# A stencil and a masked attention pool on one core: neighbours added by GpSimd from the loaded tile, squares and sides added by VectorE in PSUM, carries moved to ScalarE

### What is the reference?

```python
# step 1, a stencil on the 2048 x 512 plane with reflected edges; zX, zY, zR one number per batch entry
x = x + zX*(left + right - 2*x) + zY*(above + below - 2*x) + zR*x*(1 - x)
# step 2, hidden = x
scores = tanh(hidden @ W1 + b1) @ v             # W1 is 512 x 128, v has 128 entries
mask by prompt type: prefix (l <= j), postfix (l >= j) or all but l == j
p = softmax(where(mask, scores, -1e30));  pooled = (p @ hidden) / count(mask)
x = x + pooled
```

### Which lines change?

It does the following.

- GpSimd adds the neighbours from the loaded tile itself; the scaled copy `xs` is gone, and so is GpSimd's adding of the square. GpSimd also takes pair 0.
- ScalarE squares without scaling; the factor -zR goes into a VectorE pass that adds the square to PSUM, and zX into a second pass that adds the sides and writes `X1`. An inside pair so takes two VectorE passes of one kind, pair 0 as well.
- All carries go from VectorE to ScalarE, as do three short copies of the opening (`columns`).
- Pairs 1 and 3 use `U` as their PSUM home (`home`), all others `xps`; `gone(p)` counts the pairs that must be evicted before the home of pair p is free.
- The three tridiagonal matrices are built one after the other in the opening, with their first half in PSUM.
- The first W1 product is made in two halves of 256 columns, ahead of the loop, and the first scores wait for the flag of `decision`.
- In a step, TensorE takes the stencil before the scores; VectorE evicts pairs 2k+4 and 2k+5; pair 2's load goes ahead of the load of W1; there are six warm-up products (`WARM`) in place of four at the start.

```diff
-WARM = 4
+WARM = 6
...
-        xs = sb("xs", [P, 2, 2, D])
+        XT = sb("XT", [P, S])[:, :]
...
-        zall, col, total, tall = sps[:, 256:262], sps[:, 262:264], U[:, 0, 0:1], U[:, 0, 1:3]
+        zall, col, total, tall = sps[:, 256:262], sps[:, 262:264], sps[:, 264:265], sps[:, 265:267]
...
+        def home(p):
+            return U if p in (1, 3) else xps
+
+        def gone(p):
+            return {1: 0, 2: 1, 3: 2}.get(p, p)
...
-                    sp.wait_ge(s_xs, q + 1)
+                    sp.wait_ge(s_lr, q + 1)
                     if q in ASIDE:
                         sp.wait_ge(s_ux, aside(q))
                     else:
                         sp.wait_ge(s_sq, inside(q))
                         sp.wait_ge(s_A, inside(q))
-                    if p == XS:
-                        sp.wait_ge(s_st0, 1)
...
             load(0)
             load(1)
+            load(2)
             sp.dma_start(W1s[:, :, :], W1.rearrange("(c p) a -> p c a", p=P)).then_inc(s_w, 16)
-            for p in range(2, 2 * XS - 1):
+            for p in range(3, 2 * XS - 1):
                 load(p)
...
+            def squared(p):
+                w = len(tiles_of(p))
                 for h in range(w):
                     x_there(act, p, h)
                 if p >= 3:
-                    act.wait_ge(s_lr, p - 2)
-                act.wait_ge(s_z, 1)
-                to = tps[:, :, :] if p == 0 else xs[:, p % 2, 0:w, :]
...
+                    act.wait_ge(s_ev, p - 2)
+                nc.scalar.activation(sq[:, p % 3, 0:w, :], xin[:, p % XS, 0:w, :], ACT.Square).then_inc(s_sq, 1)
...
             def factor_of_x(p):
                 n = kind(p)
-                act.wait_ge(s_ev, p)
+                for h in range(2):
+                    x_there(act, p, h)
+                act.wait_ge(s_ev, gone(p))
                 act.wait_ge(s_tri, 2)
-                nc.scalar.activation(xps[:, :, :], xin[:, p % XS, :, :], ACT.Identity,
+                nc.scalar.activation(home(p)[:, :, :], xin[:, p % XS, :, :], ACT.Identity,
                                      bias=cdia[:, n:n + 1], scale=nzR[:, n:n + 1]).then_inc(s_u, 1)
...
-                    act.wait_ge(s_h, k - 1)
+                    act.wait_ge(s_h, k)
...
             def carry(j):
                 at, to = carried(j)
                 act.wait_ge(s_U, j + 1)
+                act.wait_ge(s_T, to + 1)
                 nc.scalar.activation(X1[at:at + 1, to, :], bank(j)[0:1, :], ACT.Copy).then_inc(s_cz, 1)
...
+            def columns():
+                act.wait_ge(s_col, 1)
+                nc.scalar.activation(vb[:, :], col, ACT.Copy).then_inc(s_vb, 1)
+                nc.scalar.activation(vabs[:, :], col[:, 0:1], ACT.Abs).then_inc(s_vabs, 1)
+                act.wait_ge(s_ti, 16)
+                nc.scalar.activation(tfrow[:, :], ti[:, :], ACT.Copy).then_inc(s_tf, 1)
+
+            squared(0)
+            squared(1)
+            columns()
+            squared(2)
             for i in (0, 1):
                 keep_x1T(i)
-            square_scaled(2)
+            factor_of_x(3)
             for i in (2, 3):
                 keep_x1T(i)
-            x_scaled(3)
+            squared(4)
             for k in range(KG):
-                if 2 * k + 3 in ASIDE:
-                    factor_of_x(2 * k + 3)
-                if 2 * k + 4 < PAIRS:
-                    x_scaled(2 * k + 4)
-                    squares(2 * k + 4)
+                j = GB * (k - 1)
                 if k == KG - 1:
                     keep_x1T(LAST)
                 tanh(k)
                 if k + 1 < KG:
-                    if 2 * k + 5 < PAIRS:
-                        x_scaled(2 * k + 5)
                     for i in group(k + 1)[0:2]:
                         keep_x1T(i)
                 else:
                     tanh_last()
+                if k >= 1:
+                    carry(j)
+                    carry(j + 1)
+                if 2 * k + 6 < PAIRS:
+                    squared(2 * k + 6)
                 exp(k)
                 if k + 1 < KG:
                     for i in group(k + 1)[2:4]:
                         keep_x1T(i)
                 else:
                     exp_last()
+                if 2 * k + 5 in ASIDE:
+                    factor_of_x(2 * k + 5)
+                if k >= 1:
+                    carry(j + 2)
+                    carry(j + 3)
                 weights(k)
             weights_last()
...
-                pool.wait_ge(s_xs, p + 1)
-                if p >= 4:
+                src, to = xin[:, p % XS, 0:w, :], lr[:, p % 3, 0:w, :]
+                for h in range(w):
+                    x_there(pool, p, h)
+                if p >= 3:
                     pool.wait_ge(s_ev, p - 2)
                 pool.tensor_tensor(to[:, :, 0:D:D - 1], src[:, :, 1:D - 1:D - 3], src[:, :, 1:D - 1:D - 3], ALU.add)
                 pool.tensor_tensor(to[:, :, 1:D - 1], src[:, :, 0:D - 2], src[:, :, 2:D], ALU.add).then_inc(s_lr, 1)
...
             def above_below(p):
                 m = aside(p)
                 pool.wait_ge(s_near[m % 2], near_loaded(p))
-                if p - 3 > 0:
-                    pool.wait_ge(s_loc, inside(p - 3) - 1)
-                else:
-                    pool.wait_ge(s_st0, 1)
+                pool.wait_ge(s_ev, p - 2)
                 pool.tensor_tensor(sq[:, p % 3, :, :], near[:, m % 2, 0, :, :], near[:, m % 2, 1, :, :], ALU.add).then_inc(s_ud, 1)
...
-                else:
-                    add_square(p)
...
-            for p in range(1, 4):
+            for p in range(5):
                 local(p)
             for k in range(KG):
-                if 2 * k + 4 < PAIRS:
-                    local(2 * k + 4)
                 if 2 * k + 5 < PAIRS:
                     local(2 * k + 5)
                 sums(k)
+                if 2 * k + 6 < PAIRS:
+                    local(2 * k + 6)
...
             def tridiagonal(n):
-                link(vec.tensor_scalar(tri[:, n, :], ident[:, :], cdia[:, n:n + 1], None, ALU.mult))
-                vec.scalar_tensor_tensor(out=tri[:, n, :], in0=offd[:, :], scalar=z[:, 1, n:n + 1], in1=tri[:, n, :],
+                by = U[:, 0, n * P:(n + 1) * P]
+                link(vec.tensor_scalar(by, ident[:, :], cdia[:, n:n + 1], None, ALU.mult))
+                vec.scalar_tensor_tensor(out=tri[:, n, :], in0=offd[:, :], scalar=z[:, 1, n:n + 1], in1=by,
                                          op0=ALU.mult, op1=ALU.add).then_inc(s_tri, 1)
...
             def evict(p):
+                w, n, to = len(tiles_of(p)), kind(p), home(p)[:, 0:len(tiles_of(p)), :]
                 if p in ASIDE:
-                    return evict_aside(p)
-                w = len(tiles_of(p))
-                dve.wait_ge(s_A, inside(p))
-                dve.wait_ge(s_loc, inside(p) - 1)
-                vec.tensor_tensor(X1[:, 2 * p:2 * p + w, :], xps[:, 0:w, :], lr[:, p % 3, 0:w, :], ALU.add).then_inc(s_ev, 1)
...
+                    m = aside(p)
+                    dve.wait_ge(s_u, m)
+                    vec.tensor_tensor(to, to, xin[:, p % XS, :, :], ALU.mult).then_inc(s_ux, 1)
+                    dve.wait_ge(s_ux, m)
+                    dve.wait_ge(s_ud, m)
+                    vec.scalar_tensor_tensor(out=to, in0=sq[:, p % 3, :, :], scalar=z[:, 1, n:n + 1], in1=to,
+                                             op0=ALU.mult, op1=ALU.add).then_inc(s_vert, 1)
+                    dve.wait_ge(s_vert, m)
+                else:
+                    m = inside(p)
+                    dve.wait_ge(s_A, m)
+                    dve.wait_ge(s_sq, m)
+                    vec.scalar_tensor_tensor(out=to, in0=sq[:, p % 3, 0:w, :], scalar=nzR[:, n:n + 1], in1=to,
+                                             op0=ALU.mult, op1=ALU.add).then_inc(s_sqd, 1)
+                    dve.wait_ge(s_sqd, m)
+                dve.wait_ge(s_lr, p + 1)
+                vec.scalar_tensor_tensor(out=X1[:, 2 * p:2 * p + w, :], in0=lr[:, p % 3, 0:w, :], scalar=z[:, 0, n:n + 1], in1=to,
+                                         op0=ALU.mult, op1=ALU.add).then_inc(s_ev, 1)
...
-                if LAST - GB <= j < LAST:
-                    dve.wait_ge(s_cz, j - (LAST - GB) + 1)
+                if j < LAST:
+                    dve.wait_ge(s_cz, j + 1)
                 vec.scalar_tensor_tensor(out=outs[:, j % OS, :], in0=bank(j), scalar=fac[:, i:i + 1], in1=X1[:, i, :],
                                          op0=ALU.mult, op1=ALU.add).then_inc(s_o, 1)
 
             def middle(j):
-                for m in (0, 1):
-                    carry(j + m)
-                    output(j + m)
+                output(j)
+                output(j + 1)
...
             settings()
             constants()
             tridiagonal(0)
-            first_pair()
-            columns()
-            tokens()
+            tridiagonal(1)
+            tridiagonal(2)
+            evict(0)
             evict(1)
+            evict(2)
             biases()
+            evict(3)
             decision()
```

(93 more changed lines are left out.)

42 lines of the change are left out of this document (1 added, 41 removed).

### Where does the old version spend its time?

How to read it: one execution, slowest core, us unless ns; L and a number is a source line. 1 busy time by engine, 2 the same in 40 slices (tenths; PEclk the granted TensorE clock), 3 DMA queues, 4 the chain that set the end, 5 groups by cost and what they waited for, 6 DMA issues and landing times.

```text
span 129.3 us, 1783 instructions
## 1 busy us (share of the span) xinstructions
PE 116.4 (90%) x460; PEld 69.2 (54%) x460; DVE 94.4 (73%) x156; ACT 84.0 (65%) x133; POOL 74.8 (58%) x86
## 2 busy tenths in 40 slices
PE   6799899399899999999909999999999999999960
PEld 5747764292457255755606455754765575466410
DVE  5769919710697699689996499769959997339770
ACT  1669966975599698769706098769887645136330
POOL 5526989999179959936991029955994610001000
PEclk9999999955999999999985699999999999999998
DMA  2999895580449977986059566964041404504564
GB/s 84 268 320 376 313 323 182 169 316 4 162 143 265 289 242 231 319 262 200 1 168 321 174 226 198 338 235 152 8 132 57 141 18 142 167 3 155 164 205 156
DMA packets 13860, 24.66 MB, mean 191 GB/s; under 512 B 1490, under 2 KB 2004, under 8 KB 13848
## 3 DMA queue, kind: packets, MB, share of 16 engines
q1 hardware_dynamic: 13836, 24.52, 58.3%
q10 hardware_dynamic: 12, 0.00, 0.0%
HBM read 16.13 MB, written 8.39 MB: 190 GB/s over the span
## 4 chain that ended last, share of the span: by engine, by line
PE 61%; DVE 12%; issue 8%; POOL 6%; ACT 4%; DMA 3%; SPq 2%; ACTq 0%; DVEq 0%; POOLq 0%
PE U L976 15%; PE hps L929 14%; PE xps L911 11%; PE tps L919 10%; PE sps L945 4%; DMA xin<-in_x 3%; POOL lr L498 3%; DVE X L662 2%; ACT xs L336 2%; POOL sq L514 2%; DVE outs L741 2%; ACT sq L343 2%; PE xps L976 1%; DVE tri L622 1%; DVE tfrow L673 1%
## 5 line engine op out<-in xcount | busy, mean ns | idle before, releaser
L498 POOL TENSOR_TENSOR lr<-xs 128x1020 f32<-128x1020 f32 (+1 forms) x16 | 29.4, 1837 | 0.0
L929 PE MATMUL hps<-x1T,W1s 128*128 128x512 f32 x64 | 29.3, 600 | 0.0
L976 PE MATMUL U<-X,M 128*128 128x512 f32 x60 | 29.0, 605 | 0.0
L662 DVE TENSOR_TENSOR X<-xps,lr 128x1024 f32<-128x1024 f32 (+1 forms) x9 | 10.5, 1165 | 19.1 <-PE xps L911 19.0
L366 ACT ACTIVATE x1T<-tps 128x512 f32<-128x512 f32 x33 | 18.1, 592 | 8.3 <-PE tps L919 7.6
L911 PE MATMUL xps<-xin,tri 128*128 128x512 f32 x38 | 22.5, 721 | 0.0
L741 DVE SCALAR_TENSOR_TENSOR outs<-U,fac,X 128x512 f32<-128x512 f32 x30 | 21.9, 731 | 0.7 <-ACT X L413 0.6
L919 PE MATMUL tps<-ident,X 128*128 128x128 f32 x132 | 19.3, 293 | 3.4 <-DVE X L654 3.2
L714 DVE COPY X<-U 1x512 f32<-1x512 f32 x28 | 18.8, 671 | 4.6 <-PE U L976 4.6
L505 POOL TENSOR_TENSOR lr<-lr,sq 128x1024 f32<-128x1024 f32 (+1 forms) x9 | 20.2, 2248 | 2.2 <-ACT sq L350 1.0
L919 PEld LDWEIGHTS tps<-ident,X 128*128 128x128 f32 x132 | 16.6, 154 | 7.9 <-issue 4.2
(11 more groups left out here) (106 smaller groups left out, 122.1 us busy)
## 6 DMA issues: line engine op xcount, KB each, us to landing
out<-outs SPq DMA_DIRECT2D x32, 252.0 KB
xin<-in_x SPq DMA_DIRECT2D x30, 256.0 KB, 3.3
ab<-in_x SPq DMA_DIRECT2D x28, 256.0 KB, 4.3
xin<-in_x SPq DMA_DIRECT2D x2, 252.0 KB
W1s<-in_L_cond_W SPq DMA_DIRECT2D x1, 256.0 KB, 4.7
xin<-in_x SPq DMA_DIRECT2D x2, 66.0 KB
out<-outs SPq DMA_DIRECT2D x2, 64.0 KB
xin<-in_x SPq DMA_DIRECT2D x6, 2.0 KB
```

What stands on the lines that cost most here:

```text
L498: pool.tensor_tensor(to[:, :, 1:D - 1], src[:, :, 0:D - 2], src[:, :, 2:D], ALU.add).then_inc(s_lr, 1)
L929: last = mm(hps[:, :], W1s[:, c, :], x1T[:, k % 2, c, :], start=(c == 0), stop=(c == DC - 1))
L976: mm(bank(j), weights, X1[:, i, :], start=True, stop=True).then_inc(s_U, 1)
```

### How long did it take before?

| | |
|---|---|
| median of 3 runs | 132.22 us (129.27, 132.22, 132.41) |
| the profiled execution | 131.05 us, of it a span of 129.3 us from first to last instruction |
| PE busy | 116.4 us, 90% of the span |
| DVE, ACT, POOL busy | 94.4, 84.0, 74.8 us |
| mean granted TensorE clock | 0.943 of 2.4 GHz |

### What was predicted before the run?

The prediction took TensorE as the bound at 11.62 us a step, with losses in the opening and around step 2: 131.05 - 6.7 - 6.3 = 118.0 us for the profiled execution, plus 1.2 for a median of 119.2, range 116.8 to 124.4.

### Faster or slower?

New time over old: 0.929, so faster.

The changed kernel takes 121.17 us in the median where the kernel before takes 131.41; the ratio is 0.929, 95% interval 0.911 to 0.948. The profiled execution took 120.91 us, its span 119.2. (One of its four executions, at a mean granted clock of 0.77, took 144.82 us; the ratio leaves it out, no trace of it was kept, and whether it is the prediction's slower case stays open.) In a later job the medians were 121.20 and 129.96, ratio 0.935 (0.930 to 0.940); the experiments are compared with that one. They ran in three jobs, in which the kernel before took 129.8 to 130.0 us.

What follows compares the result with a forecast made beforehand.

Steps and rivals of the forecast that it cites:

- the prediction's slower case: In the steps, waits of TensorE feed back on the clock, giving about 134 us; chance 0.02.
- Third matrix: Building the third tridiagonal matrix in the opening instead of step 2 wins 6.3 us (29.56 becomes 23.24).
- Opening: Before step 2, VectorE's passes run without a gap from 9.85; its W1 product starts at 39.15, not 45.88: 6.7 us won.
- The step: In the steps, TensorE's unchanged instructions stay the bound at 11.62 us a step, with the loop at 11.36.
- The loop sets the step: In six steps, the stencil, evict, factor and carry loop takes 12.0 us, not 11.62: 2.3 us more, 121.5; chance 0.08.
- Carries at nothing: In the steps, moving the carries from VectorE to ScalarE is not on TensorE's path: no time counted.
- Half products: In the opening, eight more weight loads are covered by TensorE's 1.5 us wait: nothing; uncovered, up to 2 us.
- W1's load: In the opening, loading W1 behind pair 2 is covered, since its first use is at some 16 us.
- Port rival: In the opening, GpSimd's earlier start holds VectorE's constants, stencil 0 up to 1.8 us later: 121.0; chance 0.15.
- Clock rival: In the opening, the clock falls after TensorE's wait before the scores: 3.4 us more, 122.6; chance 0.27.
- the forecast case: The whole kernel comes out at the forecast median of 119.2 us, with no rival occurring; chance 0.35.
- Stencil 0 at full rate: In the opening, the longer warm-up makes the first stencil 1.72 us, not 2.89: up to 1.2 us less, 118.0; chance 0.10.

Runs made afterwards that it cites:

- e4: The changed kernel with the first half of each tridiagonal matrix kept in SBUF, at the same place in the opening; 124.48 us, ratio 0.952.
- e6: The changed kernel with the carries of all groups but the last back on VectorE, each in front of its output; 119.34 us, ratio 0.918.
- e2: The changed kernel with two carries put ahead of the factor of x in ScalarE's queue in each step; 119.79 us, ratio 0.923.
- e10: The changed kernel with the first W1 product made in one piece again; 120.19 us, ratio 0.927.
- e7: The changed kernel with the third tridiagonal matrix built in step 2 again, beside a GpSimd addition, with SBUF operands alone; 123.81 us, ratio 0.953.
- e8: The changed kernel with the third tridiagonal matrix built in step 2 again, its first half in PSUM; 121.06 us, ratio 0.932.
- e9: The changed kernel with the flag before pair 3's evict and stencil 4 ahead of the second two transposes; 118.49 us, ratio 0.917.

### Why was the prediction right, and where it was off?

- *Third matrix, 6.3 us*: right. The edit alone gave 6.0 us, and the cause given, a hold by GpSimd that an operand in PSUM avoids, is shown by the pair of runs in step 2 and by e4. That TensorE then works at half clock was right too, and is half of the price. The duration into PSUM, taken as 0.3 us, is 0.35. By the Trainium skill ("VectorE: DVE Perf Modes", Why PSUM operands drop a tier) an operand in PSUM rules out the mode that takes both SBUF read ports; the trace agrees, with 0.35 us inside a GpSimd pass of 2.43.
- *Opening, 6.7 us*: measured 5.15 (45.88 to 40.73). The start of the passes (9.85 forecast, 9.93), their 1.29 us and the aside were right. "Without a gap" was not: pair 2's stencil stands behind four warm-up products and two transposes, and came 0.81 us late. Three smaller terms made up the rest, 0.2 to 0.3 us each: scores to evict 4 (3.71, not 3.45, as the scores took 1.02 us behind their wait and not 0.79), evict 4 to stencil 6 (7.99, not 7.7, by its hand-overs), and the restarted stencil to the W1 product (5.74, not 5.5). Evict 4, in the kernel before and in the changed one:

```profile
32.49 1.22 DVE L662 TENSOR_TENSOR X<-xps,lr 128x1024 f32<-128x1024 f32 x1 [6.18 <-PE xps L911]
```

```profile
27.00 1.29 DVE L626 SCALAR_TENSOR_TENSOR xps<-sq,nzR,xps 128x1024 f32<-128x1024 f32 x1 [2.79 <-PE xps L859]
```

  Of the 5.15 us, 2.19 are the earlier start of the scores (25.48 to 23.29). Another 3.30 lie between the scores and evict 4 (7.01 us before, 3.71 now), where the granted clock was 0.50 from 27.00 on before and 1.00 here; 0.34 are lost again behind it. So the larger part of this term is the clock that did not fall. Which of the moves brought the scores forward was tried only for the halves (nothing) and the PSUM home (e4).
- *The step, 11.62*: the step of the prediction that failed is "I take TensorE as the bound"; what came is the rival "The loop sets the step", which had a chance of 0.08. The loop was named with all its links, but its sum of 11.36 lacked 0.55 us of the measured 11.91. The rows show where: a stencil with a restart, and its hand-over, is 2.00 us, not 1.72; VectorE to ScalarE takes 0.18, ScalarE to VectorE 0.11, VectorE to TensorE 0.10. A loop within 2% of the other bound should have been summed with its hand-overs. The rival's price (12.0 a step, 2.3 us) was above the 0.29 us a step found, 1.4 us in five steps.
- *Carries at nothing*: wrong in kind. Their busy time was never on the path, but their new place was: back on VectorE (e6), or ahead of the factor on ScalarE (e2), the steps take 11.62 us, 1.4 us less in five.
- *Half products*: nothing, as costed (e10). *W1's load* had no run of its own; it landed about 10.4 and its first product starts at 17.10.
- *Port rival*: did not happen. The last constant took 0.17 us at 5.90, GpSimd's pass came at 6.30, after the tile landed. The price was real (1.86 us an instruction when held, e4). Of the two rows that the prediction cites for the block, the 1.78 us begin inside a GpSimd addition, but the 2.54 us start 0.03 us before theirs, so that row does not show which of the two came second.
- *Clock rival*: in the profiled execution the scores waited 1.69 us and the clock stayed. In three profiles of edited kernels (e2, e4, e6) it fell after the same wait, and in four it stayed (both of the changed kernel, e7 and e8), so it is in part luck that the forecast case came. TensorE in e2, timeline:

```profile
22.11 1.02 PE L896 MATMUL sps<-vb,hT 128*128 128x1 f32 x8 [1.69 <-DVE fasti L644]
22.99 1.44 PE L867 MATMUL tps<-ident,X 128*128 128x128 f32 x8
24.22 3.25 PE L859 MATMUL xps<-xin,tri 128*128 128x512 f32 x4
```

  The granted clock was 0.58 from 24.20 to 27.50. The stencil took 3.25 us instead of 1.88, and the next W1 product came 5.70 us after the scores' start (27.81) instead of 4.01: 1.7 us, half of the 3.4 priced, since scores and most transposes were done before it fell. What decides whether it falls was not tried.
- *Stencil 0 at full rate*: not in the profiled execution (2.86 us); the last section has the other profiles.

The two misses, 1.55 us in the opening and 1.4 us in the steps, are the distance of 2.9 us between 118.0 and 120.91. The median was missed by 2.0 us only, because the 1.2 us added to come from the profiled execution to the median were 0.3 in the changed kernel. That the forecast lies 0.9 us nearer for it is luck.

### What carries over to other kernels?

An instruction moved off a busy engine may land behind something late in its new queue: write out the loop it closes, with each hand-over and the restart of an engine that waited. Where VectorE and GpSimd work side by side, give VectorE's SBUF-only instructions an operand in PSUM or a time when GpSimd rests; two short ones cost 6 us here, half of it through the clock that fell behind them. When a busy engine shows one long instruction in place of many short ones, look at what its neighbour does at that moment.

### What was not expected of the hardware?

A matmul group that starts after a wait took 1.95 us instead of 1.72 at the full granted clock, in every step, and the profile counts the difference as busy. A `tensor_scalar` on 128 columns took 0.35 us into PSUM and 0.29 into SBUF when nothing held it. The duration of the first stencil differed between profiles of nearly the same opening: 1.98 us in e2, e6, e8 and e9, 2.86 in the changed kernel, 3.67 in e10, and the granted clock of the profile is 1.00 at each. It moves the whole opening: ending 1.33 us earlier in e8 and 0.78 later in e10, it left the W1 product of step 2 at 39.41 and 41.54 where the changed kernel has 40.73. Differences of about a microsecond between runs can come from this alone; its cause is open.
